# A spectral scan layer, one image row at a time: five moves in the row's order, and the softplus sum done by accumulating DMA transfers

## The edit

Five moves, and one sum in another place:

- TensorE multiplies the first part (KK) of the scalar coefficient's sum when `n2` is done, not when `dk1` is;
- TensorE does the input sums 2 and 3 behind the third turn of the next row's normalised tile, not behind the first and the second;
- TensorE does the forget sum 3 ahead of the first half of the Gram matrix, not behind it;
- GpSimd's products and sums of forget gates also wait for the scalar part of the row before;
- ScalarE does the table load and Exp of softplus ahead of the reading of the coefficients AC, not behind it;
- VectorE's softplus sum is gone: GpSimd's queue issues two transfers, one for each half, that add relu to the logarithm in SBUF, right behind the transfers of the matrix part; each half of the gain waits for its own transfer.

```diff
--- before.py
+++ after.py
@@ -25,7 +25,7 @@
 
 ALL = "all"
 CHAIN = [(name, part) for names, parts in (
-    (["b_straight"], [ALL]), (["b_cross"], [ALL]), (["softplus"], [0, 1]), (["gain"], [0, 1]),
+    (["b_straight"], [ALL]), (["b_cross"], [ALL]), (["gain"], [0, 1]),
     (["inp"], [0, 1]), (["inp"], [2, 3]), (["a_straight", "a_cross"], [0]), (["a_straight", "a_cross"], [1]),
     (["trace2"], [ALL]), (["fah"], [0, 1]), (["e1"], [ALL]), (["trace4"], [ALL]), (["e2"], [ALL]), (["n4"], [ALL]), (["fah"], [2, 3]),
     (["b4"], [ALL]), (["k2", "b4e2", "dk2", "b2"], [ALL]), (["n2"], [ALL]), (["k1", "b2e1", "dk1", "b1"], [ALL]),
@@ -150,7 +150,8 @@
             gate_sums = sem("gate_sums")
             gate_read = sem("gate_read")
             soft_exp = sem("soft_exp")
-            soft_ready = sem("soft_ready")
+            soft_log = [sem(f"soft_log{h}") for h in range(2)]
+            soft_ready = [sem(f"soft_ready{h}") for h in range(2)]
             chain = sem("chain")
             squares = sem("squares")
             bx_sums = sem("bx_sums")
@@ -293,12 +294,16 @@
 
                     def n1():
 
-                        pe.wait_ge(chain, chain_at(r, "dk1", ALL))
-                        for h in range(2):
-                            for t in (KK, K1):
+                        for src in (KK, K1):
+                            if src is K1:
+                                pe.wait_ge(chain, chain_at(r, "dk1", ALL))
+                            else:
+                                pe.wait_ge(chain, chain_at(r, "n2", ALL))
+                            for h in range(2):
                                 last = nc.tensor.matmul(psA[h][:, :, :].rearrange("p a b -> p (a b)"), ident[:, :],
-                                                        t[:, h * HB:(h + 1) * HB, :].rearrange("p b c -> p (b c)"), start=t is KK, stop=t is not KK)
-                            last.then_inc(n_sums, 1)
+                                                        src[:, h * HB:(h + 1) * HB, :].rearrange("p b c -> p (b c)"), start=src is KK, stop=src is not KK)
+                                if src is not KK:
+                                    last.then_inc(n_sums, 1)
 
                     def add_gram(half):
 
@@ -335,8 +340,9 @@
                             for b in range(4):
                                 last = nc.tensor.transpose(psT[:, b, :], XN[:, 4 * g + b, :], ident[:, :])
                             last.then_inc(xn_turned, 1)
-                            if g < 2 and has_chain(r):
-                                bx(g + 2)
+                            if g == 2 and has_chain(r):
+                                bx(2)
+                                bx(3)
                     elif has_chain(r):
                         bx(2)
                         bx(3)
@@ -347,11 +353,10 @@
                     gates(3, 4)
                     if has_chain(r):
                         ah(2)
+                    if has_chain(r):
+                        ah(3)
                     if has_last(r):
                         add_gram(0)
-                    if has_chain(r):
-                        ah(3)
-                    if has_last(r):
                         add_gram(1)
                     gates(4, UNITS)
                     if has_chain(r):
@@ -376,6 +381,7 @@
                         pool.wait_ge(gate_read, UNITS * (r + 1))
                         if from_row(r, 1):
                             pool.wait_ge(traces, 2 * r)
+                            pool.wait_ge(chain, chain_at(r - 1, "scalar_part", 1))
                         if dst is FSUM and from_row(r, 1):
                             pool.wait_ge(n_sums, 2 * r)
                         TT(dst[:, :, :], FG[:, :, 0:H], FG[:, :, H:C], op).then_inc(done, 1)
@@ -387,6 +393,12 @@
                             pool.sem_inc(pool_step, 1)
                             nc.gpsimd.dma_start(x_last[:, h * HB:(h + 1) * HB, :], PAS[(m + 1) % 2][:, h * HB:(h + 1) * HB, :],
                                                 accum_op=ALU.add).then_inc(part_added[h], 16)
+                    if has_chain(r):
+                        for h in range(2):
+                            pool.wait_ge(soft_log[h], r + 1)
+                            pool.sem_inc(pool_step, 1)
+                            nc.gpsimd.dma_start(SP[:, h * HB:(h + 1) * HB, :], RL[:, h * HB:(h + 1) * HB, :],
+                                                accum_op=ALU.add).then_inc(soft_ready[h], 16)
                     forget_pair(FPROD, ALU.mult, forget_prod)
                     forget_pair(FSUM, ALU.add, forget_sum)
                     if has_last(r):
@@ -461,7 +473,7 @@
                         if has_chain(r):
                             for h in range(2):
                                 act.wait_ge(soft_exp, 2 * r + h + 1)
-                                nc.scalar.activation(halves(SP, h), halves(SP, h), ACT.Ln, bias=1.0).then_inc(soft_ready, 1)
+                                nc.scalar.activation(halves(SP, h), halves(SP, h), ACT.Ln, bias=1.0).then_inc(soft_log[h], 1)
                         if not has_next(r):
                             return
                         act.wait_ge(coef_sums, r + 2)
@@ -536,17 +548,17 @@
                     if has_last(r):
                         lnx(HB)
                     gates(0, UNITS)
+                    if has_next(r):
+
+                        act.preload_act_table_set("natural_log_exp_and_others")
+                        act.wait_ge(gate_read, UNITS * (r + 2))
+                        for h in range(2):
+                            nc.scalar.activation(halves(SP, h), halves(SP, h), ACT.Exp, scale=-1.0).then_inc(soft_exp, 1)
                     if has_chain(r):
                         for h in range(2):
                             act.wait_ge(n_sums, 2 * r + h + 1)
                             nc.scalar.activation(halves(AC, h).rearrange("p b c -> p (b c)"), psA[h][:, :, :].rearrange("p a b -> p (a b)"),
                                                  ACT.Identity, scale=-1.0, bias=1.0).then_inc(squares, 1)
-                    if has_next(r):
-
-                        act.preload_act_table_set("natural_log_exp_and_others")
-                        act.wait_ge(gate_read, UNITS * (r + 2))
-                        for h in range(2):
-                            nc.scalar.activation(halves(SP, h), halves(SP, h), ACT.Exp, scale=-1.0).then_inc(soft_exp, 1)
 
                 rows(act, row)
 
@@ -687,19 +699,18 @@
                         norm_shift(0, rstd1, nmr1, norm1_ready)
                     if has_chain(r):
                         at("b_cross", lambda h: TT(full(PBuf, h), crossed(XN, h), cf2(5, False, NB), M))
-                    if has_chain(r):
-                        v.wait_ge(soft_ready, 2 * r + 2)
-                        at("softplus", lambda h: TT(full(SP, h), full(SP, h), full(RL, h), A))
                     if has_next(r):
                         v.wait_ge(mag_guess_ready, r + 2)
                         STT(mag_newton[:, :], mag2[:, :], -0.5, guess_sq[:, :], M, M).then_inc(coef_step, 1)
                     if has_chain(r):
-                        at("gain", lambda h: STT(full(IG, h), full(SP, h), 0.1, full(IG, h), M, M), [0], needs="softplus")
+                        v.wait_ge(soft_ready[0], 16 * (r + 1))
+                        at("gain", lambda h: STT(full(IG, h), full(SP, h), 0.1, full(IG, h), M, M), [0])
                     if has_next(r):
                         v.wait_ge(coef_step, base_c + 1)
                         STT(inv_mag[:, :], mag_newton[:, :], 1.5, mag_guess[:, :], A, M).then_inc(coef_step, 1)
                     if has_chain(r):
-                        at("gain", lambda h: STT(full(IG, h), full(SP, h), 0.1, full(IG, h), M, M), [1], needs="softplus")
+                        v.wait_ge(soft_ready[1], 16 * (r + 1))
+                        at("gain", lambda h: STT(full(IG, h), full(SP, h), 0.1, full(IG, h), M, M), [1])
                     if has_last(r):
                         stats_last(0)
                     if has_chain(r):
```

More of the change, by code:

```diff
@@ L349, in row @@
                         ah(2)
-                    if has_last(r):
-                        add_gram(0)
                     if has_chain(r):
@@ L354, in row @@
                     if has_last(r):
+                        add_gram(0)
                         add_gram(1)
```

## The program it belongs to

```python
xn = ln_c(x)                                       # over the 128 channels
f = sigmoid(xn @ Wf + bf + 2.0)                    # forget gate
i = sigmoid(xn @ Wi + bi)                          # input gate
delta = softplus(xn @ Wd + bd) * 0.1
A = fft2(pad(A_taps)); A = A * 0.95 * sigmoid(|A|) / |A|
B = fft2(pad(B_taps))
inp = delta * i * complex_mul(B, xn)
h = 0
for _ in range(16):                                # the scan, pixel by pixel
    h = f * complex_mul(A, h) + inp                # f acts on real and imaginary part apart
x = x + h
```

## The kernel as it stood

| | before |
|---|---|
| median of 3 executions | 9342.2 us (9340.47 to 9344.34) |
| the profiled execution, its own time | 9347.53 us |
| its span in the trace | 9345.3 us |
| VectorE (DVE) busy | 7746.5 us, 83% |
| TensorE (PE) busy | 6556.7 us, 70% |
| ScalarE (ACT) busy | 5868.0 us, 63% |
| GpSimd (POOL) busy | 2145.8 us, 23% |
| software DMA queue (GpSimd's) | 268.47 MB, 15.3% of the 16 engines' span |

### One profiled run, no edit

The page is one execution under the profiler, slowest core; times in us unless marked ns, Lnnn a source line. Parts: engine busy times, 40 slices in busy tenths (PEclk is TensorE's granted clock), DMA queues, the critical chain, the costliest instruction groups (busy, mean ns, idle before and its releaser), DMA issues. The chain is left out here.

```text
span 9345.3 us, 119802 instructions
## 1 busy us (share of the span) xinstructions
PE 6556.7 (70%) x32270; PEld 4584.5 (49%) x32270; DVE 7746.5 (83%) x14951; ACT 5868.0 (63%) x11508; POOL 2145.8 (23%) x1157
## 2 busy tenths in 40 slices
PE   6666666666666666666666666666666765999998
PEld 3444444444444444444444444444444443888887
DVE  8888888888888888888888888888988886666665
ACT  6666666666666666666666666666666664555554
POOL 2232222222222222222222222222222221000000
PEclk8888887888888888888888788888888887999999
DMA  2332323223233322333322233223333233788887
GB/s 69 69 72 67 73 70 74 69 67 73 69 74 74 70 70 69 72 71 74 74 65 69 69 74 74 65 69 71 73 74 71 66 72 80 184 198 202 198 196 165
DMA packets 975064, 830.63 MB, mean 89 GB/s; under 512 B 76368, under 2 KB 892496, under 8 KB 958032
## 3 DMA queue, kind: packets, MB, share of 16 engines
q1 hardware_dynamic: 900688, 554.81, 22.0%
q0 software_dynamic: 73728, 268.47, 15.3%
HBM read 284.13 MB, written 270.53 MB: 59 GB/s over the span
## 5 line engine op out<-in xcount | busy, mean ns | idle before, releaser
L270 PE MATMUL ps_add<-prod_a,ident 128*128 128x512 f32 x2048 | 1337.2, 741 | 1823.3 <-DVE prod_b L689 1761.9
L321 PEld LDWEIGHTS ps_gate<-gate_w,xn_t 128*128 128x128 f32 x12288 | 1413.7, 192 | 61.9 <-issue 61.9
L270 PEld LDWEIGHTS ps_add<-prod_a,ident 128*128 128x128 f32 x2048 | 407.8, 233 | 2111.0 <-DVE prod_b L689 1731.4
L321 PE MATMUL ps_gate<-gate_w,xn_t 128*128 128x128 f32 x12288 | 1435.7, 275 | 0.4 <-ACT forget L441 0.4
L270 PE MATMUL ps_add<-prod_b,ident 128*128 128x512 f32 x2048 | 1190.6, 666 | 0.0
L388 POOL DMA_DIRECT2D x_row<-prod_a x256 | 228.5, 895 | 3602.4 <-DVE prod_a L775 3570.5
L479 ACT ACTIVATE xn<-x_row,nmr_x,rstd_x 128x128 f32<-128x128 f32 x2048 | 827.4, 482 | 212.0 <-DVE prod_b L689 212.0
L307 PE MATMUL ps_gram<-ln_x 128*128 128x129 f32 x4096 | 608.9, 310 | 415.7 <-ACT ln_x L487 415.7
L776 DVE TENSOR_TENSOR inp_vec<-inp_vec,trace 128x1024 f32<-128x1024 f32 x256 | 770.5, 3021 | 145.7 <-ACT trace L542 145.2
L307 PEld LDWEIGHTS ps_gram<-ln_x 128*128 128x128 f32 x4096 | 570.1, 220 | 606.0 <-ACT ln_x L487 548.2
L659 DVE TENSOR_TENSOR prod_a<-ps_add,forget 128x512 f32<-128x512 f32 x512 | 338.8, 681 | 604.0 <-PE ps_add L270 604.0
(11 more groups left out here) (150 smaller groups left out, 14869.8 us busy)
## 6 DMA issues: line engine op xcount, KB each, us to landing
x_block<-x_dram SPq DMA_DIRECT2D x264, 512.0 KB, 5.8
x_row<-in_x_dram SPq DMA_DIRECT2D x256, 512.0 KB, 5.2
x_row<-prod_a POOLq DMA_DIRECT2D x256, 512.0 KB, 6.1
x_row<-inp_vec POOLq DMA_DIRECT2D x256, 512.0 KB, 4.9
x_dram<-x_row SPq DMA_DIRECT2D x128, 1024.0 KB, 3.9
out_dram<-out_half SPq DMA_DIRECT2D x1024, 128.0 KB, 3.1
dft_row<-in_dft_dram SPq DMA_DIRECT2D x128, 64.0 KB, 5.1
norm_block<-norm_dram SPq DMA_DIRECT2D x132, 16.0 KB, 3.9
```

Of the source, the lines that this page charges most:

```text
L270: last = nc.tensor.matmul(psA[bank][:, :, :], ident[:, :], four(t, g), start=t is terms[0], stop=t is terms[-1])
L321: last = nc.tensor.matmul(psG[:, u % 4, b * C:(b + 1) * C], XNT[:, 4 * g + b, :], wg[:, k * C:(k + 1) * C], start=True, stop=True)
```

## Expected

The row loop was taken as bound by VectorE with what it waits for; 12.0 us a row taken off less 9.7 given back makes 2.3, times 128 about 290 us: 9050 us, range 8860 to 9230.

## Timing with the edit

Change in run time: +0.51%.

The changed kernel takes 9385.38 us (median of 4 executions, 9383.3 to 9392.97), the kernel before on the same chip 9341.33: a ratio of 1.0051, 95% interval 1.0034 to 1.0068. It is half a per cent slower, where 3% faster was forecast. The profiled execution has a span of 9384.4 us.

What follows compares the result with a forecast made beforehand.

Steps and rivals of the forecast that it cites:

- What is taken off VectorE, 12.0 us a row: VectorE, per row: forget-product wait 4.8 us, softplus sum 2.35, coefficient wait 1.2 and scalar-part blocking 3.7 go; together 12.0 us.
- the forget products' wait: VectorE's forget products: their wait for TensorE, 4.8 us a row, was to go.
- each half of the scalar part: VectorE's scalar part: blocking by GpSimd's two forget-gate products was to go, 2 x (3.05 - 1.22) = 3.7 us a row.
- the old wait of 1.2 us for its coefficient: VectorE's scalar part: its earlier wait for the coefficient, 1.2 us a row, counted as removed.
- What is given back, 9.7 us: VectorE, per row: new coefficient wait some 3 us, blocking about 2.5, added input-product waits 4.2; together 9.7 us.
- All three places: VectorE's new costs per row: coefficient wait some 3 us, blocking by GpSimd's pair about 2.5, added input-product waits 4.2.
- the input products wait: VectorE's input products: input sums behind three turns come later, waits estimated at 5.7 us a row instead of 1.5.
- A net gain of 2.3 us: The whole row: 12.0 us taken off VectorE less 9.7 given back, 2.3 us a row, about 290 us over 128 rows.
- The coefficient's 3 us: VectorE's scalar part: ScalarE's first coefficient is ready as before, so VectorE, now earlier, stands some 3 us a row.
- The pair's 2.5 us: GpSimd's pair, 5.3 us, begins behind the scalar part, outlasts 3.2 us of statistics and blocks VectorE about 2.5 us.
- The softplus sum's 2.3 us: VectorE's softplus sum: taking it off was counted as a gain of 2.35 us a row.
- The strongest way to the other side: Six accumulating transfers a row queue; softplus or row sums land 3 us or more late; about 9430 us; slower 0.10.

## Afterwards

### Why the prediction was wrong

The cause of the outcome: one of the moves, the forget sum done ahead of the Gram matrix, is a real gain of 4.1 us a row (alone in the kernel before it gave 8824.3 us, 5.4% less), and two other parts of the change give all of it back. The input sums 2 and 3, moved behind three turns, make VectorE wait for TensorE; with this move alone undone the changed kernel took 9026.2 us. GpSimd's pair (the product and the sum of the forget gates), moved behind the scalar part and the issue of the softplus transfers, blocks VectorE's small products behind the statistics; with this alone undone it took 9192.6 us. With both undone and everything else kept it took 8804.9 us, a ratio to the kernel before of 0.9423 (0.9405 to 0.9442).

Point by point:

- *What is taken off VectorE, 12.0 us a row.* Right, term by term: the forget products' wait went from 4.8 us to nothing, the softplus sum (2.3) went, each half of the scalar part took 1.22 us in place of 3.05, and the old wait of 1.2 us for its coefficient is contained in the new one.
- *What is given back, 9.7 us.* This is the step that failed. All three places were named, and all three were sized too small: the scalar part stands 458.3/113 = 4.1 us for its coefficient (3 forecast); the blocking behind the statistics is 3.1 us (2.5 forecast), and the statistics themselves begin 34.0/112 = 0.3 us late; the input products wait 661.1/112 = 5.9 us (5.7 forecast, an estimate for which no row was given), 4.4 more than before. Together 11.9 us, and not 9.7. Some 0.4 us of the row's difference lies in no term. A net gain of 2.3 us between two sums of about ten was no larger than the errors of the terms.
- *The coefficient's 3 us,* the term that was furthest off, came from a row in which TensorE ran at its full clock. The wait has two sizes in the changed kernel: of 112 rows from 1000 to 7900 us, 20 stood 2.75 us and 92 stood 4.38. In the one row shown below the clock was full and the wait 2.74. In the other the granted clock fell over the second half of the Gram matrix and the first gates, to 0.50 from 4066 to 4068 us, its lower level; that half took 3.22 us in place of 2.05, the first gate read that waits for TensorE waited 2.27 us in place of 0.63, all of ScalarE's work behind it came as much later, and the wait was 4.38. Of the 74 rows up to 5500 us, the 14 with the short wait all have that half of the Gram matrix at 2.05 us, and the 60 with the long wait all have it at 2.47 us or more. Two stretches of the changed kernel, Gram products of two rows (columns: stretch, its length, busy time and instructions of PE, PEld, DVE, ACT and POOL, granted clock, DMA share, GB/s):

```profile
4001.00:4007.20 6.20, 3.86 (x32) 3.67 (x33) 6.20 (x12) 6.20 (x15) 0.00 (x0) 1.00 0.02 4
...
4060.20:4067.30 7.10, 5.04 (x32) 4.85 (x33) 7.10 (x11) 6.47 (x15) 0.00 (x0) 0.84 0.14 34
```

- *The pair's 2.5 us* of blocking, by 5.3 us of the pair less 3.2 of statistics, leaves 0.4 us from the statistics' beginning to the pair's. In the row read it was 1.2 us (4082.4 to 4083.6), since Ln ended only with the scalar part and the second issue followed it. Without the transfers, the softplus sum back on VectorE, the blocking was 1.2 us and the kernel took 9105.3 us.
- *The softplus sum's 2.3 us* was counted as a gain, and the longer wait of the input products as a separate loss. They are largely one thing: the input sums can't begin before the crossed B product, so VectorE, freed of the sum, stands there. With the sum back on VectorE, the stretch from that product to the last input product took 14.07 us, without it 14.16. Even with the order of the input sums and the pair's place undone, that stretch is 10.95 us against 11.80 before: 0.85 us of the 2.3.
- *The strongest way to the other side,* softplus or row sums that land too late, did not happen. The transfers landed in a median of 5.0 us, and the two products of the gain that need them have 0.0 us of idle time before them; with the transfers kept and the two moves undone the kernel took 8804.9 us, no slower than with the early forget sum alone. The other side was reached through the forecast's own three costs.
- *Not settled:* the table load and Exp ahead of the coefficients. With Exp alone put behind them again the changed kernel took 9344.3 us, 0.3 us a row less, since the pair's block then moved to other instructions. What the early Exp is worth with the pair in its old place was not run, and neither was the early first half of the coefficient's sum alone. Together with the softplus transfers the two come to some 0.3 us a row: that is the difference between 8804.9 us and the 8824.3 of the early forget sum alone, and the intervals of the two do not separate them.

### What to carry to other kernels

Size a bundle of moves one by one: here one move alone was worth 5.4%, and the bundle as a whole -0.5%. Work taken off an engine just ahead of a wait is worth only what the engine that it waits for gains, so look first at what releases the next wait. When two engines block each other, moving the blocking work means choosing what it blocks: put it where the other engine waits anyway, and keep whatever may be late, such as an issue that waits for a third engine, behind it in the queue.

### What the runs showed that was not expected

Being small does not protect an instruction: `mean_dif`, 16 elements a partition and 0.18 us by itself, took 3.00 us beside GpSimd's pair, to the pair's end, and with Exp put behind the coefficients two others of 0.17 us took 2.31 us each. And the order decides: a large product of VectorE that was under way held GpSimd's product in turn, 3.50 us in place of 2.67. It is a measured case of "Issue order, not op shape, decides who blocks" in the Trainium skill, "SBUF — State Buffer", section "Who interferes with whom".
